# A macaron layer on one core: the last attention step, its drain and the last routing in an order of their own, and four result buffers for the experts

## What was changed

The last step of the last batch, the drain and the last batch's routing are no longer made by the general loop but by a function `tail` on each engine. It has its own order of the operations; the transposed probabilities of units 13 and 14 get banks of their own (SC[0] and SC[1]), those of units 14 and 15 buffers of their own, and the last z another bank; the output projection's copy, the transposes back, the addition and the transposed tokens go in halves of two tiles. The power on GpSimd is split into two calls of four columns; TensorE's filler in the drain is 2, 16 and 4 small products (`short`) in place of 3 large ones. The last batch's rows lie in a buffer of their own. In every routing the slot is now computed from `cmax` in place of a selected base (`bsel`, `base`, and the constant `ebase` are gone). The experts' results use four buffers (in `shared[0]`) in place of two, in both layers of experts. The diff, cut to its core:

```diff
@@ -37,11 +38,12 @@
 
 ROW_RES, ROW_ID, ROW_WT, ROW = D, 2 * D, 2 * D + 1, 2 * D + 2
 
-WAIT_X, WAIT_ROWS, WAIT_X1, WAIT_NORM = 5, (11, 8), 10, 3
+WAIT_X, WAIT_ROWS, WAIT_X1 = 5, (11, 8), 10
+WAIT_O, WAIT_NORM, WAIT_PICK = 2, 16, 4
 NOTOK = 2 * NT * P
...
@@ -117,6 +118,8 @@
                 self.seen = sb(f"r{f}_seen", [P, NE])
 
             def __call__(self, name, i):
+                if name == "row" and self.ring == 1 and i == NSB - 1:
+                    return row_last
                 return self.tiles[name][i if self.ring > 1 else 0]
...
@@ -135,8 +138,8 @@
         eTh = [sb(f"eTh{i}", [P, CAP], F32R) for i in range(2)]
         eTl = [sb(f"eTl{i}", [P, CAP], F32R) for i in range(2)]
         ehT = [shared[2 + i][:, 0:NI * CAP].rearrange("p (i c) -> p i c", i=NI) for i in range(2)]
-        eid = [sb(f"eid{i}", [P, 2], I32) for i in range(2)]
-        eres = [sb(f"eres{i}", [P, 2, D]) for i in range(2)]
+        eid = [sb(f"eid{i}", [P, 2], I32) for i in range(ERING)]
+        eres = [shared[0][:, i * 2 * D:(i + 1) * 2 * D].rearrange("p (c d) -> p c d", c=2) for i in range(ERING)]
 
...
                   for h in range(2)] for i in range(2)]
+
+        probT_last = [[w[:, h * 2 * SEQ:(h + 1) * 2 * SEQ].rearrange("p (j q) -> p j q", j=2) for h in range(2)]
+                      for w in (wv, rt[0]("tokT", 0)[:].rearrange("p n q -> p (n q)"))]
+        row_last = shared[1][:, 0:BT * ROW].rearrange("p (t r) -> p t r", r=ROW)
+
+        def probT_of(b, u, h):
+
+            return probT_last[u % 2][h] if (b, u // 2) == (NSB - 1, NS - 1) else probT[u % 2][h]
 
         zh = [sb(f"zh{i}", [P, TOK], F32R) for i in range(2)]
...
@@ -294,21 +306,17 @@
             nc.vector.tensor_tensor(r("hot", i)[:], cand, bc(r("cmax", i)[:], NE), ALU.is_equal) \
                 .then_inc(s["hot_ready"], 1)
 
-        N_FINAL = 9
+        N_FINAL = 7
 
         def route_weight(dve, f, i):
 
             r, s, n = rt[f], R[f], rt[f].n
             fin, b = s["final"], i * N_FINAL
-            dve.wait_ge(s["hot_ready"], i + 1)
-            nc.vector.tensor_tensor(r("bsel", i)[:], r("hot", i)[:], ebase[:].unsqueeze(1).to_broadcast([P, n, NE]),
-                                    ALU.mult).then_inc(fin, 1)
             dve.wait_ge(s["exl_ready"], i + 1)
             nc.vector.tensor_reduce(r("den", i)[:], r("exl", i)[:], AX.X, ALU.add).then_inc(fin, 1)
+            dve.wait_ge(fin, b + 1)
+            nc.vector.reciprocal(r("rden", i)[:], r("den", i)[:]).then_inc(fin, 1)
             dve.wait_ge(fin, b + 2)
-            nc.vector.tensor_reduce(r("base", i)[:], r("bsel", i)[:], AX.X, ALU.add).then_inc(fin, 1)
-            nc.vector.reciprocal(r("rden", i)[:], r("den", i)[:]).then_inc(fin, 1)
-            dve.wait_ge(fin, b + 4)
             nc.vector.tensor_scalar(r("half", i)[:], r("rden", i)[:], 0.5, None, ALU.mult).then_inc(fin, 1)
 
         def read_ranks(dve, f, i, ranks):
...
             nc.vector.tensor_tensor(r("rsel", i)[:], r("rk", i)[:], r("hot", i)[:], ALU.mult).then_inc(fin, 1)
-            dve.wait_ge(fin, b + 7)
...
-            nc.vector.tensor_tensor(r("d1", i)[:], r("rank", i)[:], r("base", i)[:], ALU.add).then_inc(s["slot"], 1)
+            nc.vector.scalar_tensor_tensor(r("d1", i)[:], r("cmax", i)[:], -float(CAP), r("rank", i)[:], ALU.mult,
+                                           ALU.add).then_inc(s["slot"], 1)
             nc.vector.scalar_tensor_tensor(row[:, :, ROW_WT], r("rank", i)[:], float(CAP), r("half", i)[:], ALU.is_lt,
                                            ALU.mult).then_inc(s["id_set"], 1)
-            dve.wait_ge(fin, b + 9)
+            dve.wait_ge(fin, b + 7)
             dve.wait_ge(s["slot"], i + 1)
             dve.wait_ge(s["id_set"], 2 * i + 2)
-            nc.vector.tensor_tensor(r("dest", i)[:], r("d1", i)[:], r("over", i)[:], ALU.add) \
-                .then_inc(s["dest_ready"], 1)
+            nc.vector.scalar_tensor_tensor(r("dest", i)[:], r("over", i)[:], float(SLOTS), r("d1", i)[:], ALU.add,
+                                           ALU.add).then_inc(s["dest_ready"], 1)
 
         def route_scatter(pool, f, i):
...
+        T_BANKS = {2 * NS - 3: SC[0], 2 * NS - 2: SC[1]}
+
+        def t_banks(b, u):
+
+            return T_BANKS.get(u, PT) if b == LAST else PT
+
+        def z_bank(b, s):
+            return SC[0][0] if (b, s) == LAST_STEP else Z
...
+        LAST = NSB - 1
+        LAST_STEP = (LAST, NS - 1)
+
+        def run(batch, tail):
+
+            for b in range(NSB):
                 batch(b, b % 2)
+            tail(LAST, NS - 1, LAST % 2)
...
+            def tail(b, s, par):
+                n = BT
+                normalise(b, 2 * s)
+                normalise(b, 2 * s + 1)
+                pool.wait_ge(R[1]["x_done"], b)
+                pool.wait_ge(R[1]["dest_ready"], b)
+                route_scatter(pool, 1, b - 1)
+                rstd, vars_ = rt[1]("rstd", b), rt[1]("vars", b)
+                pool.wait_ge(last_var, 1)
+                nc.gpsimd.tensor_tensor(rstd[:, n:2 * n], vars_[:, n:2 * n], mhalf[:, 0:n], ALU.pow) \
+                    .then_inc(last_rst, 1)
+                pool.wait_ge(last_vare, 1)
+                nc.gpsimd.tensor_tensor(rstd[:, 0:n], vars_[:, 0:n], mhalf[:, 0:n], ALU.pow) \
+                    .then_inc(R[1]["rstd_ready"], 1)
+                pool.wait_ge(R[1]["x_done"], b + 1)
+                pool.wait_ge(R[1]["dest_ready"], b + 1)
+                route_scatter(pool, 1, b)
...
+            def tail(b, s, par):
+                for i in range(2):
+                    for h in range(2):
+                        exps(b, 2 * s + i, h)
+                z_high(b, s - 2)
+                probT_even(b, 2 * s - 2)
+                probT_even(b, 2 * s - 1)
+                probT_even(b, 2 * s)
+                residual(1, b - 1, x2, range(2, 4))
+                z_high(b, s - 1)
+                probT_even(b, 2 * s + 1)
+                z_high(b, s)
+                act.wait_ge(o_part, NV)
+                for h in range(2):
+                    nc.scalar.activation(oT[:, 2 * h:2 * h + 2, :].rearrange("p t d -> p (t d)"),
+                                         PJ[:, h * SEQ:(h + 1) * SEQ], ACT.Copy).then_inc(oT_half, 1)
+                for h, bank in enumerate((SC[0][1], PT[0])):
+                    act.wait_ge(R[1]["tT_ps"], b + h + 1)
+                    nc.scalar.activation(rt[1]("tokT", b)[:, 2 * h:2 * h + 2, :].rearrange("p n q -> p (n q)"),
+                                         bank[:, 0:SEQ], ACT.Identity, bias=bcol[:], scale=gcol[:]) \
+                        .then_inc(last_tT, 1)
+                residual(1, b, x2, range(0, 2))
+                route_exp(1, b)
+                residual(1, b, x2, range(2, 4))
             load_exp_table(2)
...
+            def tail(b, s, par):
+                r, n = rt[1], BT
+                maxima(b, 2 * s)
+                maxima(b, 2 * s + 1)
+                inverse_sums(b, 2 * s)
+                route_pick(dve, 1, b - 1)
+                route_weight(dve, 1, b - 1)
+                probT_odd(b, 2 * s - 2)
+                inverse_sums(b, 2 * s + 1)
+                read_ranks(dve, 1, b - 1, RANKS)
+                probT_odd(b, 2 * s - 1)
+                z_low(b, s - 2)
+                probT_odd(b, 2 * s)
+                route_final(dve, 1, b - 1)
+                z_low(b, s - 1)
+                probT_odd(b, 2 * s + 1)
+                z_low(b, s)
+
+                mv, vars_, rstd, row = r("mv", b), r("vars", b), r("rstd", b), r("row", b)
+                dve.wait_ge(R[1]["x_done"], b)
+                for h in range(2):
+                    two = slice(2 * h, 2 * h + 2)
+                    dve.wait_ge(o_back_half, h + 1)
+                    nc.vector.tensor_tensor(x2[:, two, :], SC[1][h][:, 0:SEQ].rearrange("p (t d) -> p t d", d=D),
+                                            x1y[par][:, two, :], ALU.add).then_inc(added_half, 1)
+                    dve.wait_ge(added_half, h + 1)
+                    for j in range(2 * h, 2 * h + 2):
+                        ins = nc.vector.bn_stats(r("st", b)[:, j, :], x2[:, j, :])
+                    ins.then_inc(last_stats, 1)
+                dve.wait_ge(last_stats, 2)
+                for j in range(n):
+                    ins = nc.vector.bn_aggr(mv[:, j, :], r("st", b)[:, j, :])
+                ins.then_inc(last_moments, 1)
+                dve.wait_ge(last_moments, 1)
+                nc.vector.tensor_scalar(vars_[:, n:2 * n], mv[:, :, 1], 1.0 + EPS, EPS * EPS, ALU.mult,
+                                        ALU.add).then_inc(last_var, 1)
+                nc.vector.tensor_scalar(vars_[:, 0:n], mv[:, :, 1], EPS, None, ALU.add).then_inc(last_vare, 1)
+                nc.vector.tensor_copy(row[:, :, ROW_ID], tokid[:, seq(b)]).then_inc(R[1]["id_set"], 1)
+                dve.wait_ge(last_rst, 1)
+                for j in range(n):
```

(139 more changed lines are left out.)

61 lines of the change are left out of this document (31 added, 30 removed).

## The computation

```python
def _layer_norm(x, g, b, eps=1e-05): ...
def _L0_attn_ref(x, w_q, w_k, w_v, w_o):        # 16 heads of 64, D = 128
    scale = 1.0 / sqrt(64)
    q, k, v = [einsum('bsd,hdk->bhsk', x, w) for w in (w_q, w_k, w_v)]
    weights = softmax(einsum('bhqk,bhmk->bhqm', q, k) * scale, axis=-1)
    z = einsum('bhqm,bhmk->bhqk', weights, v)   # then (b, s, h * dk)
    return x + einsum('bse,ed->bsd', z, w_o)
def _L0_ffn_ref(inputs, gate_weight, ln_gamma, ln_beta, wi, wo, ...):
    tokens = _layer_norm(inputs.reshape(-1, H), ln_gamma, ln_beta)
    logits = tokens @ gate_weight.T             # 8 experts
    probs = softmax(logits); top1 = argmax(logits); onehot = one_hot(top1, E)
    rank = sum((cumsum(onehot, axis=0) - onehot) * onehot, axis=-1)
    keep = rank < CAPACITY                      # 256 slots an expert
    dispatch = zeros((E, CAPACITY, H)).at[top1, where(keep, rank, 0)].add(tokens * keep[:, None])
    h = gelu(einsum('ech,ehi->eci', dispatch, wi))           # I = 512
    expert_out = einsum('eci,eih->ech', h, wo)
    return inputs + (probs[top1] * keep)[:, None] * expert_out[top1, slot]
x = x + 0.5 * _L0_ffn_ref(_layernorm(x), ...)   # x: 16 x 256 x 128, float32
x = x + _L0_attn_ref(_layernorm(x), w_q, w_k, w_v, w_o)
x = x + 0.5 * _L0_ffn_ref(_layernorm(x), ...)
```

## The kernel as it stood

| what | before |
|---|---|
| median of 3 runs | 762.04 us (761.8 to 762.26) |
| the profiled execution, its own time | 761.98 us |
| its span in the trace | 760.1 us |
| busy: PE, PEld, DVE, ACT, POOL | 696.4, 530.9, 491.3, 502.7, 372.5 us |
| chain that ended last | PE 79%, POOL 5%, DVE 5%, issue 4%, DMA 4%, ACT 2% |
| 205 to 270 us: PE busy, granted clock | 65.00 of 65.00 us, 1.00 |
| 676.6 to 695 us: PE busy, granted clock | 15.33 of 18.40 us, 1.00 |
| 695 to 710 us: PE busy, granted clock | 8.47 of 15.00 us, 0.75 |
| 720 to 761 us: PE busy, granted clock | 27.66 of 41.00 us, 0.91 |

### Profiler output for the unedited kernel

How to read it: one execution, slowest core, us unless ns; L and a number is a source line. 1 busy time by engine, 2 the same in 40 slices (tenths; PEclk the granted TensorE clock), 3 DMA queues, 4 the chain that set the end, 5 groups by cost and what they waited for, 6 DMA issues and landing times.

```text
span 760.1 us, 14718 instructions
## 1 busy us (share of the span) xinstructions
PE 696.4 (92%) x4938; PEld 530.9 (70%) x4938; DVE 491.3 (65%) x1352; ACT 502.7 (66%) x1534; POOL 372.5 (49%) x253
## 2 busy tenths in 40 slices
PE   5971996999999999999999999999999999996793
PEld 3831964677777777777777777777777777774493
DVE  6861523766777777678767776776777676774251
ACT  3650324787688778777877787788778777772231
POOL 4675442444435374545436543635374455543243
PEclk9575999999999999999999999999999999999798
DMA  9962340000000100010001000100000000000220
GB/s 254 341 203 65 92 155 1 16 15 1 1 1 1 30 28 2 1 29 29 1 1 52 1 1 1 37 1 1 16 10 1 1 17 5 1 2 18 73 85 24
DMA packets 37657, 30.69 MB, mean 40 GB/s; under 512 B 4138, under 2 KB 34557, under 8 KB 37584
## 3 DMA queue, kind: packets, MB, share of 16 engines
q1 hardware_dynamic: 32192, 23.14, 10.4%
q0 software_dynamic: 4096, 5.94, 2.3%
q10 hardware_dynamic: 1296, 0.69, 0.3%
HBM read 15.40 MB, written 18.97 MB: 45 GB/s over the span
## 4 chain that ended last, share of the span: by engine, by line
PE 79%; POOL 5%; DVE 5%; issue 4%; DMA 4%; ACT 2%; POOLq 0%; DVEq 0%; SPq 0%
PE SC L1071 16%; PE Z L1108 16%; PE PT L1086 14%; PE SC L1056 5%; PE SC L1057 4%; PE SC L1058 4%; POOL disp L351 3%; PE PJ L1119 2%; PE SC L1094 2%; PE PJ L1120 2%; PE PJ L1121 2%; PE SC L1096 2%; PE SC L1095 2%; PE PJ L412 1%; PE Z L412 1%
## 5 line engine op out<-in xcount | busy, mean ns | idle before, releaser
L620 POOL TENSOR_TENSOR shared<-shared,rsum 128x1024 f32<-128x1024 f32 x128 | 239.7, 1893 | 226.7 <-DVE rsum L899 226.7
L721 ACT ACTIVATE shared<-SC,nbias 128x256 f32<-128x256 f32 x512 | 234.6, 481 | 81.9 <-DVE nbias L890 81.9
L890 DVE TENSOR_REDUCE nbias<-SC 128x2 f32<-128x512 f32 x256 | 160.2, 683 | 27.3 <-PE SC L1071 26.8
L1086 PE MATMUL PT<-ident,shared 128*128 128x128 f32 x1024 | 132.9, 272 | 0.3 <-DVE X L906 0.2
L1086 PEld LDWEIGHTS PT<-ident,shared 128*128 128x128 f32 x1024 | 119.4, 141 | 18.6 <-issue 0.8
L1071 PE MATMUL SC<-kT,qT 64*128 64x256 f32 x1024 | 128.1, 389 | 1.0 <-DVE kT L885 1.0
L721 ACT ACTIVATION_READ_ACCUMULATOR shared<-SC,nbias 128x1 f32 x512 | 109.0, 213 | 0.0
L906 DVE COPY X<-PT 128x512 f32<-128x512 f32 x128 | 88.2, 689 | 31.2 <-PE PT L1086 31.2
L1071 PEld LDWEIGHTS SC<-kT,qT 64*128 64x128 f32 x1024 | 93.7, 186 | 20.9 <-issue 12.4
L731 ACT ACTIVATE X<-PT 128x512 f32<-128x512 f32 x128 | 77.0, 602 | 39.5 <-PE PT L1086 39.2
L1108 PE MATMUL Z<-X 128*64 128x256 f32 x512 | 69.4, 392 | 1.7 <-DVE X L906 0.8
(11 more groups left out here) (157 smaller groups left out, 1174.8 us busy)
## 6 DMA issues: line engine op xcount, KB each, us to landing
disp<-empty SPq DMA_DIRECT2D x8, 516.0 KB, 5.9
wqk<-disp SPq DMA_DIRECT2D x12, 258.0 KB, 2.9
X<-in_x_dram SPq DMA_DIRECT2D x4, 512.0 KB, 7.0
ewo<-in_wo_dram SPq DMA_DIRECT2D x8, 256.0 KB, 7.5
x_dram<-shared SPq DMA_DIRECT2D x4, 512.0 KB, 5.9
X<-in_wi_dram SPq DMA_DIRECT2D x8, 256.0 KB, 5.5
shared<-x_dram SPq DMA_DIRECT2D x8, 256.0 KB, 2.9
out_dram<-r_row SPq DMA_DIRECT2D x8, 256.0 KB, 2.5
```

The source lines that it names most:

```text
L620: nc.gpsimd.tensor_tensor(v, v, bc(rsum[q][:], SEQ), ALU.mult).then_inc(prob_ready, 1)
L721: ins = nc.scalar.activation(prob[u % 4][:, h, c, :], SC[u % 2][h][:, c * SEQ:(c + 1) * SEQ], ACT.Exp, bias=nbias[u % 4][:, k:k + 1], accu ...
L890: nc.vector.tensor_reduce(nbias[u % 4][:, 2 * h:2 * h + 2], SC[u % 2][h][:].rearrange("p (c k) -> p c k", c=2), AX.X, ALU.max, negate=True ...
L1086: ins = nc.tensor.transpose(PT[h][:, j * SEQ + c * P:j * SEQ + (c + 1) * P], prob[u % 4][:, h, c, j * P:(j + 1) * P], ident[:])
```

## Timing with the edit

New time over old: 0.9937, so faster.

Before took 761.92 us (median of 14 runs, 760.29 to 764.4), the changed kernel 757.11 us (14 runs, 754.25 to 759.64). The ratio is 0.9937, 95% interval 0.9921 to 0.9952: faster by 4.8 us or 0.6%. The profiled execution of the changed kernel took 757.38 us, its span is 755.6 us (before 760.1).

What follows compares the result with a forecast made beforehand. It took the kernel as bound by TensorE through the attention, but from the last step on by a chain of waits across four engines. Terms 2.9 + 0.6 + 0.6 + 1.8 + 0.2 + 2.0 = 8.1 us, less handovers: 754.3 us, range 751.5 to 757.5.

Steps and rivals of the forecast that it cites:

- The last step and drain: Last step and drain: normalisations start about 1 us earlier, same durations, projection's copy at about 692.3 us: minus 2.9 us.
- The halves: Last routing: copy, transposes back, addition and statistics overlap in halves: minus 0.6 us.
- the smaller power: Last routing: only 4 of the power's 8 columns are waited for, about 1.05 in place of 1.67 us: minus 0.6.
- the rows and logits: Last routing: two operations leave, transposes and copy in halves, two logit products follow, TensorE at half clock: minus 1.8 us.
- The dropped base selection: Last routing: dropping the base selection gives 0.2 us.
- Four buffers: End of first experts: GpSimd issues scatters back to back, attention starts about 2.0 us earlier; second experts gain 0.
- The strongest way to a slower time: Second experts: shorter filler leaves TensorE at half clock, up to 22 us more, about 765 us with half; slower 0.04.

## Review

### Why the prediction was right in the main, and its gain too large by three microseconds

I had forecast a sum of 8.1 us less and, with something taken off, 754.3 us. Measured were 757.11 us, 4.8 us less than before: inside the range, and 0.4 us from its upper end. The direction and the place were right: **the kernel is faster because the last step, the drain and the last routing, all on one chain, became shorter: 73.16 to 67.59 us between the last step's first maximum and the last scatter, 5.57 us less.** The same stretch took 67.44 us with these parts alone, and 73.08 us with the four result buffers alone.

The profiled execution is 4.5 us shorter, 3.6 less than the sum. Most of that is missing ahead of the last step: 2.0 us were forecast there, and 1.05 us were lost. The last step and the drain gave 0.84 us less than forecast, the stretch behind them 0.55 more. Term by term:

- *The last step and drain give 2.9 us.* They gave 2.06. The step that failed was that the operations would keep their durations in the new order. DVE's equality `r_hot` took 1.69 us in place of 0.19, because it was now issued while GpSimd normalised and was held until GpSimd was done; the ranks and the transposes behind it waited, and the chain that ended last runs through it. With the pick moved ahead of GpSimd's work `r_hot` took 0.19 us again, but the next operation, `r_half`, was held for 1.68 us, and only 0.29 us were won. An order in which neither is held was not tried, so how much of the 0.84 us the hold explains is open.
- *The halves give 0.6, the smaller power 0.6, the rows and logits 1.8: 3.0 us.* They gave 3.55 (10.91 to 7.36 us from the projection's copy to the logits' maximum). That the size is about right is in part luck: I had kept TensorE at half clock. It was at full clock, and the eight logit products took 1.12 in place of 1.85 us. With the halves but without the filler that bridges the wait ahead of the last tokens, the clock was at 0.50 as I had reckoned, and the stretch took 8.26 us: a gain of 2.65, not 3.0, and another 0.86 us were lost behind the logits. With all work undivided but the filler kept it took 9.50 us, so the halves and the divided power are worth 2.14 us beside the filler.
- *The dropped base selection gives 0.2.* From the logits' maximum to the experts' first transpose it gave 0.14.
- *Four buffers give 2.0 us, and the attention starts that much sooner.* The wait for a free buffer went (3.68 us on DVE before), but the stretch of the last eight scatters became only 1.5 us shorter, 12.52 to 11.03 us, since GpSimd then waited for results. That is the mis-sized part of the term. And what the buffers gained did not reach the last step in the profiled run, which the prediction had no term for. TensorE ran at half clock for longer in two places. In the first experts the granted clock was 0.57 from 75 to 80 us, before 0.73, and the first of these eight scatters came 0.79 us late (0.21 of it from before the experts). Then the attention's first power started 0.61 us earlier but its third group of scores 1.29 us later (138.63 to 139.92 us), with the clock at 0.50 until about 127 us, before until about 122. Whether the change brings this or chance is not shown. With two more filler products in front of the attention the clock stayed at 1.00 in that run, and from the power to the third scores it took 23.03 in place of 26.53 us. In the times the buffers alone gave a ratio of 0.9986 (0.9970 to 1.0001), and the change 0.9957 without them and 0.9937 with them. So they are worth some 1.1 to 1.5 us of the 4.8 on average, with intervals that also allow nothing.
- *The strongest way to a slower time: half clock in the second experts.* It did not happen in the changed kernel's trace, but it did in those of two variants, with the pick moved and without the filler: 34.98 and 33.97 us in place of 32.1 to 32.4. At most 2.9 us, not the 11 I had reckoned with: the clock came back, and was 0.92 on average from 722 to 726 us in both. That the changed kernel was spared may be luck of its one trace.

What stays open is why the new last part alone measured 3.3 us less (ratio 0.9957) where its trace is 5.7 us shorter from the last step on. That trace lost 2.9 us ahead of the last step: 0.70 in the first load, the most of the rest in stretches at half clock in the first experts and at the attention's start, and nothing in its waits for buffers, though these were longer (5.75 against 3.68 us). The load and the clock vary from trace to trace, and the changed kernel's 14 runs span 5.4 us; whether the timed runs lose at the same places was not seen. So 5.57 us less in the last part and 1.05 us more ahead of it explain the profiled run of the change, and not the median.

### What to carry to other kernels

At the end of a software pipeline the general loop's order no longer fits: work that had other steps to hide behind stands on the chain. Writing it out by hand, in halves and with free banks, took 5.57 us off it here. Cost each moved operation by what runs on the other engines at its new place, not by its old duration. Keep TensorE busy across short waits that precede its products (0.90 us on the logits and 0.86 behind them here), and check the filler again after each speed-up: it runs out earlier or later against what it bridges, and a filler that runs at half clock itself delays what stands behind it. One trace doesn't tell what the clock does on average; lay several beside each other before you count such a stretch as a gain or a loss.

### What the runs showed of the hardware

- Three small DVE operations that read and write SBUF were held to the end of a GpSimd tensor operation that ran beside them: `r_hot` (two SBUF inputs) took 1.69 us in place of 0.19, `r_rsel` (two SBUF inputs) 0.46 in place of 0.18, `r_half` (one input, 4 columns) 1.68 in place of 0.17. They ended 0.02 to 0.05 us behind it. A reciprocal and a reduction issued just after GpSimd had begun were not held: 0.18 us (683.45, GpSimd from 683.43) and 0.19 us (681.84, GpSimd from 681.80). Nor was `r_rk`, with one of its two inputs in PSUM: 0.18 us (683.90, in the kernel before, GpSimd from 681.84 to 685.58).
- At the attention's start, from the first power to the third scores, it was 23.03 us with the granted clock at 1.00 throughout, and 24.63, 25.3 or 26.5 us with it at 0.50 for a time, in the other seven traces. From there to the last step all eight take 538.89 to 539.22 us.
- In the first experts the clock came back at different times as well. The five traces with a granted clock of 0.50 to 0.57 from 75 to 80 us reach the eighth scatter from the end at 95.76 to 97.22 us, the three with 0.73 to 0.77 at 94.82 to 95.02 us. TensorE took their first rows at 71.89 to 72.64 us, in one of the five at 73.30.
- How long TensorE had stood just ahead did not alone decide the clock in the second experts: it held at 1.00 after 1.61 us, and fell after 3.31 us in one trace and after 0.73 us in another.
- DVE's waits for a scatter to land were 3.68 us in one trace and 5.75 in another with the same two buffers, and the stretch that holds them took 12.52 and 12.51 us. A longer wait was not a longer stretch.
